# A macaron block on one core: the order of one attention iteration, rewritten step by step

**Profile.** One profiled execution on the slowest core, in us unless ns is written; L12 is line 12 of the kernel. 1 busy time (PEld: TensorE's weight loads), 2 busy tenths in 40 slices (PEclk: granted clock), 3 DMA queues, 4 the chain that ended last, 5 costly groups with the idle time before them and its releaser, 6 DMA issues.

```text
span 1100.3 us, 33868 instructions
## 1 busy us (share of the span) xinstructions
PE 966.4 (88%) x14666; PEld 751.6 (68%) x14666; DVE 713.9 (65%) x1441; ACT 522.9 (48%) x1104; POOL 259.2 (24%) x243
## 2 busy tenths in 40 slices
PE   4789998989999887999999988788998989999884
PEld 2567777777777765777777766666677776777773
DVE  4766877768778746566665546566877768677721
ACT  2254565636556453333333323154555646556552
POOL 7201421222232123011111100202422223232111
PEclk9698999989999998999999989598999999999998
DMA  5010101101010100000000001010101001010101
GB/s 121 10 21 6 21 7 21 21 6 25 7 21 11 17 7 6 2 3 3 3 2 4 3 2 21 1 21 3 24 7 21 17 11 25 7 21 7 21 7 43
DMA packets 46258, 16.73 MB, mean 15 GB/s; under 512 B 36769, under 2 KB 46113, under 8 KB 46113
## 3 DMA queue, kind: packets, MB, share of 16 engines
q1 hardware_dynamic: 45296, 14.19, 6.7%
q10 hardware_dynamic: 816, 0.39, 0.1%
HBM read 3.04 MB, written 1.05 MB: 4 GB/s over the span
## 4 chain that ended last, share of the span: by engine, by line
PE 64%; DVE 20%; ACT 8%; issue 5%; POOL 2%; DMA 0%; SPq 0%; POOLq 0%; DVEq 0%; ACTq 0%
PE bank L1257 10%; PE bank L1412 8%; DVE negm L916 7%; PE bank L1239 6%; PE bank L1298 5%; PE bank L1228 5%; PE bank L1262 5%; PE bank L1219 4%; ACT PT L1030 3%; ACT yT L1097 2%; DVE qkl L910 2%; PE bank L1221 2%; PE bank L1220 2%; PE bank L1207 2%; PE bank L1317 2%
## 5 line engine op out<-in xcount | busy, mean ns | idle before, releaser
L916 DVE TENSOR_REDUCE negm<-bank 128x2 f32<-128x512 f32 x256 | 164.9, 686 | 97.0 <-PE bank L1228 95.9
L1030 ACT ACTIVATE PT<-bank 128x512 f32<-128x512 f32 x256 | 139.4, 599 | 72.1 <-PE bank L1241 69.8
L1043 ACT ACTIVATE qkh<-bank 128x512 fp32r<-128x512 f32 x128 | 76.8, 600 | 137.6 <-PE bank L1221 137.1
L680 POOL TENSOR_TENSOR bdv<-mixT,own_half 128x512 f32<-128x512 f32 x64 | 83.8, 1344 | 224.8 <-DVE mixT L905 224.8
L687 POOL TENSOR_TENSOR bdo<-maskP,own 128x512 f32<-128x512 f32 x64 | 99.2, 1583 | 151.6 <-DMA maskP<-maskT 151.6
L1257 PE MATMUL bank<-PT,v 128*32 128x256 f32 x2048 | 128.7, 391 | 1.6 <-ACT PT L1030 1.3
L910 DVE TENSOR_TENSOR qkl<-bank,qkh 128x512 fp32r<-128x512 f32 x128 | 87.9, 687 | 62.3 <-ACT qkh L1043 61.8
L1036 ACT ACTIVATE attn<-bank 128x256 f32<-128x256 f32 x128 | 69.8, 652 | 93.9 <-PE bank L1257 92.5
L1257 PEld LDWEIGHTS bank<-PT,v 128*32 128x32 f32 x2048 | 90.2, 167 | 31.3 <-issue 15.6
L1219 PE MATMUL bank<-xTh,Wh 128*128 128x256 f32 x256 | 91.0, 356 | 22.4 <-DVE x L954 11.3
L1228 PE MATMUL bank<-qkh 64*128 64x256 f32 x512 | 67.8, 339 | 38.5 <-DVE negm L916 38.5
(11 more groups left out here) (213 smaller groups left out, 1888.0 us busy)
## 6 DMA issues: line engine op xcount, KB each, us to landing
pvT<-pv SPq DMA_DIRECT2D x256, 32.0 KB
maskP<-maskT SPq DMA_DIRECT2D x64, 32.0 KB, 1.9
x<-L_attn_hidden_states SPq DMA_DIRECT2D x1, 896.0 KB, 8.8
out<-x SPq DMA_DIRECT2D x1, 896.0 KB, 4.8
bdv<-L_ffn_Wq SPq DMA_DIRECT2D x1, 512.0 KB, 4.6
bdv<-L_ffn_Wk SPq DMA_DIRECT2D x1, 512.0 KB, 7.0
bdv<-L_ffn_Wv ACTq DMA_DIRECT2D x1, 256.0 KB, 5.9
bdv<-L_ffn_Wo SPq DMA_DIRECT2D x1, 256.0 KB, 7.5
```

The costliest lines, as they stand in the source:

```text
L916: dve.tensor_reduce(negm[:, :, DH * (h % 2) + h // 2], bank[b][:, :].rearrange("p (n j) -> p n j", n=NT), X, ALU.max, negate=True).then_in ...
L1030: act.activation(PT[:, slot + a, :, :], read(f"ST{c}{a}")[:, :].rearrange("p (t i) -> p t i", t=NT), ACT.Exp, scale=DH ** -0.5).then_inc(f ...
```

**Starting point.**

| | before |
|---|---|
| time, median of 3 runs (lowest to highest) | 1105.43 us (1104.14 to 1105.77) |
| time of the profiled execution, its span | 1102.04 us, 1100.3 us |
| mean granted TensorE clock | 0.947 |
| busy: PE, PEld, DVE, ACT, POOL | 88%, 68%, 65%, 48%, 24% |
| share of the chain that ended last: PE, DVE, ACT, issue | 64%, 20%, 8%, 5% |
| stretch 296 to 344 us (48 us): busy PE, DVE, ACT, POOL | 44.56, 36.16, 27.73, 12.42 us |
| first `qkl` of one iteration to first `qkl` of the next (261.98, 308.86 us) | 46.9 us |
| DVE `qkl`, one (L910); ACT `qkh`, one (L1043) | 687 ns, 600 ns |
| four matmuls of a `shift` step (L1228, at 322.75 us) | 0.50 us |
| DVE `gsel` and `mask` in `top` 3 (L895, L896), mean | 693, 692 ns |
| DVE `mix`, two instructions (L903) | 0.50 us |
| 32 matmuls of a `vmix` step (L1298, at 240.69 us) | 1.15 us |

**Reference program.**

```python
def ffn(x):                                    # x: (B, T, 128), called on layernorm(x)
    q = einsum('btc,hdc->bhtd', x, Wq)         # 16 heads of 64
    k = einsum('btc,hdc->bhtd', x, Wk)
    w, sel = top_k(einsum('btc,hec->bthe', x, Ws), 2)
    mix_v = sum_k(sigmoid(w) * one_hot(sel))   # (B, T, 16, 8)
    v = einsum('bthe,bted->bhtd', mix_v, einsum('btc,edc->bted', x, Wv))
    probs = softmax(einsum('bhid,bhjd->bhij', q * scale, k))
    attn = einsum('bhij,bhjd->bihd', probs, v)
    _, sel_o = top_k(einsum('btc,hec->bthe', x, Wd), 2)
    mask_o = one_hot(sel_o).sum(axis=3)
    return einsum('bthe,bthd,efd->bthf', mask_o, attn, Wo).sum(axis=2)

x = x + 0.5 * ffn(layernorm(x))
x = x + deltanet(layernorm(x))
x = x + 0.5 * ffn(layernorm(x))
```

**Patch.** The list of one attention iteration is written out in full and in another order. `scores` 0 and 1 stand together ahead of the maxima `mT1`, 2 and 3 are one step apart; `omix0` stands between `values` 0 and `values` 1, where before `values` 1 came after `qk` 0 and 1, `omix1` and two scores. `qk` 0 and 1 come after `top` 2, and `top` 3 and `mix` stand ahead of `shift` 0, not behind it. `stats` and `normalize` move from the end to the middle. At the end `values` 3 comes ahead of `qk` 7, and `shift` 5, 6 and 7 alternate with `vmix` 1, 2 and 3. `LAST_ATTENTION`, where pieces of the next phase are laced into the last iteration, gets new marks. The list of bank uses for the first front of the second phase is made in the order in which it now runs. No instruction is added or taken out.

```diff
-BETWEEN = {0: ["v", "mT1", "blocks"], 1: ["xT", "aT"], 2: ["low", "gate", "pv0"], 3: [("qk", 0), "omix1"],
-           4: [("qk", 2)], 5: [("shift", 1), ("qk", 4)], 6: [("shift", 3), ("qk", 6)], 7: [("shift", 5), ("qk", 7), "vmix0"], 8: [("shift", 7)]}
-AFTER = {2: [("top", 0), "omix0", "pv1", ("top", 1)], 3: [("top", 2), ("qk", 1)],
-         4: [("shift", 0), ("top", 3), "mix", "res", ("qk", 3)],
-         5: [("shift", 2), "pvT", ("qk", 5)], 6: ["mT0", ("shift", 4)],
-         7: [("shift", 6), "vmix1"], 8: ["vmix2", "vmix3", "stats", "denT", "weights", "normalize"]}
-FFN_ORDER = []
-for k in range(9):
-    if k < 8:
-        FFN_ORDER.append(("attend", ("scores", k)))
-    FFN_ORDER += [(STAGE_OF.get(what, "front"), what) for what in BETWEEN.get(k, ())]
-    if k and k % 2 == 0:
-        FFN_ORDER.append(("attend", ("values", k // 2 - 1)))
-    FFN_ORDER += [(STAGE_OF.get(what, "front"), what) for what in AFTER.get(k, ())]
+ATTEND_STEPS = [("scores", 0), "v", ("scores", 1), "mT1", "blocks", "xT", ("scores", 2), "low", "aT", ("scores", 3), "gate", "pv0",
+                ("values", 0), ("top", 0), "omix0", ("top", 1), ("values", 1), "pv1", "pvT", ("top", 2), ("qk", 0), ("qk", 1),
+                ("top", 3), "mix", ("scores", 4), ("shift", 0), "omix1", ("scores", 5), ("shift", 1), ("qk", 2), ("qk", 3),
+                ("values", 2), "stats", "res", ("qk", 4), "normalize", ("scores", 6), ("shift", 2), ("qk", 5), ("scores", 7), ("shift", 3),
+                "vmix0", ("qk", 6), "mT0", ("shift", 4), ("values", 3), ("qk", 7), ("shift", 5), "vmix1", ("shift", 6), "vmix2",
+                ("shift", 7), "vmix3", "denT", "weights"]
+FFN_ORDER = [(STAGE_OF.get(what, "attend" if what[0] in ("scores", "values") else "front"), what) for what in ATTEND_STEPS]
...
-            phase = [Jobs([job for job in ffn_jobs(("front",)) if job[0] not in early], base, 1)]
+            first = ffn_jobs(("front",))
+            if early:
+                first = []
+                for taken in [taken for _, taken in LAST_SCAN] + [FRONT_REST]:
+                    first += [job for stage, what in FFN_ORDER if stage == "front" and what in taken for job in FFN_BANKS.get(what, ())]
+            phase = [Jobs(first, base, 1)]
```

More of the change, by code:

```diff
@@ L141 @@
 FIRST_INPUTS = {"xT", "low", "gate", "pv0", "pv1", ("top", 0), ("top", 1)}
[L145 to L152, removed]
@@ new lines @@
+LAST_ATTENTION = parts(FFN_ORDER, [(("scores", 0), [("pre", "stats")]), (("scores", 1), [("pre", "normalize")]), (("scores", 2), [("pre", "xT")]),
+                                   (("scores", 3), [("pre", "conv3"), ("pre", "conv2")]), (("values", 0), [("pre", "conv1"), ("pre", "conv0")]),
+                                   ("omix0", [("pre", "silu")]), (("values", 1), [("pre", "proj0"), ("pre", "proj1"), ("front", "norms")]),
+                                   (("scores", 4), [("front", "beta"), ("front", "keys"), ("front", "gates"), ("next", "stats")]),
+                                   (("scores", 5), [("front", "tq"), ("next", "normalize")]), (("values", 2), [("front", "gram00"), ("front", "gram01"), ("next", "xT")]),
+                                   ("res", [("front", "gram02"), ("front", "gram03"), ("front", "X0_0"), ("next", "conv3"), ("next", "conv2")]),
+                                   (("scores", 6), [("front", "gram10"), ("front", "gram11"), ("next", "conv1"), ("next", "conv0")]),
+                                   (("scores", 7), [("front", "gram12"), ("front", "gram13"), ("next", "silu")]),
```

**Estimate beforehand.** The prediction took TensorE to bound an attention iteration; waits of 4.0 us against 3.3, put at plus 0.6 us an iteration over some 14 iterations, gave plus 8 us and a forecast of 1112 us, between 1098 and 1123.

**After the run.** Change in run time: +0.99%.

| | before | after |
|---|---|---|
| time, median (lowest to highest), 6 runs each | 1105.6 us (1104.14 to 1111.55) | 1118.42 us (1112.17 to 1123.21) |
| ratio after to before, 95% interval | | 1.0099 (1.0069 to 1.013) |
| span and mean granted TensorE clock of the profiled execution | 1100.3 us, 0.947 | 1114.0 us, 0.936 |
| granted clock in the timed runs of after | | 0.925 to 0.944 |

A forecast was written before the change was run, and what follows sets the result against it.

The forecast's parts named there:

- TensorE bounds an iteration: Attention iteration: of 46.9 us, about 43.6 are TensorE's own steps and some 3.3 waits, nearly all for VectorE.
- The residual and low-part waits: TensorE's waits for the residual and a low part in an attention iteration: removed, 1.4 us an iteration.
- the one before the third rough score: TensorE's wait before `shift` 2 in an attention iteration: removed, 0.9 us, as other steps now lie between.
- the sum of 4.0 us: TensorE's waits in one attention iteration after the change, 4.0 us against 3.3 before.
- Two new waits, 2.3 and 1.3 us: TensorE waits for VectorE in an attention iteration: 2.3 us before `shift` 1, about 1.3 us before `shift` 6.
- 0.4 stays: TensorE's wait before `shift` 7, at the end of an attention iteration, still 0.4 us.
- an iteration becomes 0.6 us longer: Attention iteration: waits of 4.0 us against 3.3, given as plus 0.6 us, over some 14 iterations plus 8 us.
- the change keeps every instruction, so only these waits can move: Attention iteration: with no instruction changed, only TensorE's waits, some 3.3 us of 46.9, could change.
- A drop of the clock may come more often: Granted clock: a longer idle stretch may bring a drop more often; no size given, left in the range.
- The strongest other way: VectorE reaches `top` 3 earlier, maxima follow at once: new wait 1.3 us, minus 0.4 an iteration, 1100 us; faster 0.29.
- the plus of 8 us that the sum gave: Whole kernel: plus 0.6 us of waits an attention iteration over some 14 iterations, plus 8 us.

**Why the prediction was right, and where it was right by luck.**

The main cause of the measured loss is the granted TensorE clock. In the new order VectorE does the fourth part of the top-2 selection and the expert mix before the score maxima that TensorE needs to write the next rough scores; TensorE stands still for 2.33 us, and in most iterations the clock falls at that wait or right behind it (0.81 in the 8 us around it, where it was 1.00 before). It fell in 11 of 13 iterations after and in 4 of 13 before. With 1.98 us of unused matmuls put into just that wait, everything else as changed, the kernel took 1107.6 us, 1.0002 of the time before (0.9975 to 1.0029); without them it is at 1.0099, and no drop was left at that wait. In the profiled executions this accounts for the 13 regular iterations, 7.1 us of a difference of 13.7: 9.6 us more above the undisturbed length, nearly all of it low clock, less 2.6 us that the new order gains. Of the rest, 6.1 us lie behind the last iteration, most of it low clock too, 4.1 us lie between the attention phases, whose cause stays open, and the start is 3.6 us shorter. The Trainium skill, "TensorE: Matmul & The Clock Gate", Part 1: The HAM clock gate, says that the low clock is the default and that activity lifts it. The trace agrees as far as the rows go: 1.4 us after the end of the idle 2.33 us the projections' matmuls begin to start 0.21 us apart instead of 0.12, at a granted clock of 0.50, the step from 2.4 to 1.2 GHz, and with the filling in the wait they don't, in the iteration shown.

Point by point:

- "TensorE bounds an iteration, some 3.3 us of it are waits": held, it is 3.4 us before the change.
- "The residual and low-part waits and the one before the third rough score go": held, none is left in two regular iterations. A fourth, 0.53 us before the sixth rough score, went too; the sum of 4.0 us needs that, though the prediction doesn't name it.
- "Two new waits, 2.3 and 1.3 us, and 0.4 stays": held almost to the digit, 2.33, 1.19 and 0.37 us. Adding up what each engine does between two steps, in the order of the list, gave them: from the end of the second projection VectorE was to need 6.1 us and TensorE 3.8, and it was 6.1 and 3.7.
- "The sum of waits goes from 3.3 to 4.0 us, so an iteration becomes 0.6 us longer": the first half held (3.4 to 4.1), the second is the step that failed. It rests on "the change keeps every instruction, so only these waits can move", which took the time of TensorE's own steps as fixed. At full clock an iteration took 46.65 us after and 46.85 before: the steps got about 0.9 us shorter, which ate the 0.7. Part of it can be read: a score step with another score step behind it takes 1.05 us from start to start, with a transpose behind it 1.15. The rest wasn't tested.
- "A drop of the clock may come more often; I leave that in the range": this was the term that mattered. A mean iteration is 1.5 us above the undisturbed one after and 0.75 us before; over 13 iterations the difference is 9.6 us. Filling the wait made the kernel 10.8 us faster.
- 1112 us, 1098 to 1123: 1118.4 us is in the range and the direction is right. That is luck as much as insight: the plus of 8 us that the sum gave rests on a term that came out as nothing, and the measured plus of 13 us was made for the larger part by a term that the sum left out.
- The strongest other way, maxima that follow early enough: it did not happen, the wait was 2.33 us and not 1.3. It takes moving those two steps behind the maxima in the list, and then the wait goes whole: that took 1070.0 us, 48 us less than the change and 30 less than this way's 1100. The list as changed had this gain in it, and lost it by the place of two entries.

So the wait counts twice. Its own length, 2.33 us an iteration, only took back what the new order had won elsewhere; the 1.4 us or so of low clock behind it are the loss. Taking the wait away gives back both, 3.8 us an iteration.

**What to carry to other kernels.**

Where TensorE is the bound, add up its waits one by one and not in total: here one of 2.3 us did more harm than several of 0.4 to 0.9 us, because the clock fell behind it in nine of 13 iterations, and behind the pair of 0.9 us before in three of 13. In a list that all engines walk, an entry without work for TensorE still has a place on VectorE: put long side work behind the reduction that frees the banks for the next matmuls. To tell a wait from the clock behind it, fill the wait with matmuls whose result nobody reads, measure their length first, and look whether the drop is gone from that wait or has only come at another.

**What the runs showed of the hardware.**

- Matmuls that nobody reads, in a wait, made the kernel faster (1118.4 to 1107.6 us).
- A wait of 1.2 us of TensorE was followed by a drop of the granted clock in 0 to 5 of 13 iterations, from kernel to kernel: none once the wait of 2.33 us was taken away, 2 in the changed kernel, 5 with that wait filled by two wide matmuls. A low stretch lasted about 4 us, sometimes 7, and one of 4 us cost an iteration some 1.5 us. What decides whether it comes was not found.
- A float32 matmul of 128x256 is two entries in the trace, 0.23 us apart, and 9 of them took 4.15 us, twice the 2.1 us that one entry each would give. The projections' float32r matmuls, also 256 columns wide, are one entry each and start 0.12 us apart.
- Added instructions can cost where they are not. With four fillers in each full attention iteration the untouched DeltaNet phase showed seven new waits of up to 1.9 us inside a group of 32 matmuls, for which the profile names no releaser, 10.2 us in all; with the clock falling there (0.57 in 500 to 520 us, 1.00 after) the stretch between the attention phases took 38 us longer. With two wide fillers it had eight such waits at another group, 6.2 us, and with nine fillers none. Why they come was not tried; a comparison of kernels with different instruction counts should look at the untouched phases first.
